# Both layers' weight products placed ahead of the first codes in a graph network kernel

## The edit

VectorE's first memset is split in two, and the dummy products wait for the first part alone. The load of x is issued behind the weights on the queues of SyncE and ScalarE. TensorE transposes the message weights after the first pick, forms both layers' fused weights in banks of their own (6 and 5, 7 and 4), and only then transposes the first codes. Two of the six picks move behind the first codes, and VectorE counts them in batches 1 and 2 of step 0. The x transposes, the first layer's products and its first aggregation stand earlier in steps 0 and 1. The diff, cut where lines only repeat the surroundings:

```diff
--- before.py
+++ after.py
@@ -50,8 +50,8 @@
 MID = 1562.0
 LATE = 19750
 WINDOWS = (0, 5, 1, 2, 3, 4)
-FOUND = (0, 1, 2, 3, 4, 7)
-UBANK = (0, 1, 2, 3, 6)
+FOUND = (0, 1, 2, 3, 0, 1)
+UBANK = (2, 3, 6, 0, 1)
 KW = 126
 WARM = 500
 YW = 2 * H + 1
@@ -306,6 +306,8 @@
...
+            sp.dma_start(X0[0:P, 0:XHALF, :], x.rearrange("(b p) f -> p b f", p=P)[:, 0:XHALF, :]).then_inc(x_in[0], 16)
+
...
             sp.wait_ge(kwin0_in, 2 * 16)
-            sp.dma_start(X0[0:P, 0:XHALF, :], x.rearrange("(b p) f -> p b f", p=P)[:, 0:XHALF, :]).then_inc(x_in[0], 16)
             sp.wait_ge(estart_ready, 1)
...
@@ -505,7 +506,8 @@
             MAGIC = 12582912.0
 
 
-            v.memset(yparts_flat, 1.0).then_inc(yone_ready, 1)
+            v.memset(yparts_flat[:, 0:WARM + 130], 1.0).then_inc(yone_ready, 1)
+            ch.add(v.memset(yparts_flat[:, WARM + 130:], 1.0))
             dve.wait_ge(dst_in, 32)
             ch.done(v.tensor_copy(dst_f[0:P, :], dst_i[0:P, :]))
             dve.wait_ge(rows_set, 4)
@@ -549,7 +551,7 @@
             count(3)
             pointers(1, 3)
             dve.wait_ge(est_t, 1)
-            v.tensor_copy(estart_i[0:1, :], bank(0)[0:1, 0:NS]).then_inc(estart_ready, 1)
+            v.tensor_copy(estart_i[0:1, :], bank(1)[0:1, 0:NS]).then_inc(estart_ready, 1)
 
             def low_codes(j):
 
@@ -579,9 +581,6 @@
             low_codes(slice(0, 1))
             fifths(slice(0, 1))
             high_codes(slice(0, 1), 1)
-            count(4)
-            count(5)
-            pointers(3, 5)
             dve.wait_ge(ewin_in, 16)
             v.tensor_copy(ewin_f[0:P, :], ewin_i[0:P, :]).then_inc(ewin_ready, 1)
             dve.wait_ge(codes_twice, 2)
@@ -637,14 +636,18 @@
                     dve.wait_ge(ewin_t, 1)
                     ch.done(v.tensor_tensor(ecode, bank(5, SC * NS).rearrange("p (c s) -> p s c", c=SC),
                                             sbase.unsqueeze(2).to_broadcast([128, NS, SC]), ALU.subtract))
-                if (0, 3) <= at <= (1, 3):
-                    y_rest(6 * it + i - 3)
-                if at == (0, 5):
+                    count(4)
+                if at == (0, 2):
+                    count(5)
+                    pointers(3, 5)
+                if (0, 1) <= at <= (1, 1):
+                    y_rest(6 * it + i - 1)
+                if at == (1, 1):
                     dve.wait_ge(kwin_in, 8 * 16)
                     low_codes(slice(1, 5))
-                if at == (1, 0):
+                if at == (1, 2):
                     fifths(slice(1, 5))
-                if at == (1, 1):
+                if at == (1, 3):
                     high_codes(slice(1, 5), 4)
                 if at == (2, 3):
                     dve.wait_ge(codes_twice, 4)
@@ -954,6 +957,7 @@
             for r in range(2):
                 act.dma_start(wm_in[r][0:H, :, :], w_msg[r].rearrange("(c p) k -> p c k", p=H)).then_inc(w_in, 16)
                 act.dma_start(bm_in[r], b_msg[r].rearrange("(k o) -> k o", o=1)).then_inc(w_in, 16)
+            act.dma_start(X0[0:P, XHALF:NB, :], x.rearrange("(b p) f -> p b f", p=P)[:, XHALF:NB, :]).then_inc(x_in[1], 16)
             act.wait_ge(w_in, W_LOADS)
             act.wait_ge(consts, 13)
             for r in range(2):
@@ -962,30 +966,31 @@
                 act.wait_ge(wt_ready, r + 1)
                 act.activation(wmt[r], bank(5 + r, 4 * H), ACT.Copy).then_inc(wt_copied, 1)
             act.wait_ge(w0t_ready, 1)
-            act.activation(w0t[:, :], bank(6, H), ACT.Copy)
+            act.activation(w0t[:, :], bank(4, H), ACT.Copy)
             act.wait_ge(w0_zeroed, 1)
             for lo, at in ((0, 0), (H, 2 * H)):
-                act.activation(w0bd[lo:lo + H, at:at + H], bank(6)[lo:lo + H, 0:H], ACT.Copy)
-                ins = act.activation(w0bd[lo:lo + H, at + H:at + 2 * H], bank(6)[lo:lo + H, 0:H], ACT.Copy, scale=LO)
+                act.activation(w0bd[lo:lo + H, at:at + H], bank(4)[lo:lo + H, 0:H], ACT.Copy)
+                ins = act.activation(w0bd[lo:lo + H, at + H:at + 2 * H], bank(4)[lo:lo + H, 0:H], ACT.Copy, scale=LO)
             ins.then_inc(w_done, 1)
 
             def weights(r):
 
                 act.wait_ge(wp_ready, r + 1)
-                act.activation(bias_f[32 * r:32 * r + 3, :], bank(5)[32 * r:32 * r + 3, 3 * H:7 * H], ACT.Copy
+                own, agg_w = ((6, 5), (7, 4))[r]
+                act.activation(bias_f[32 * r:32 * r + 3, :], bank(agg_w)[32 * r:32 * r + 3, 3 * H:7 * H], ACT.Copy
                                ).then_inc(bias_ready, 1)
-                act.activation(w_he[r][:, 0:3 * H], bank(6, 3 * H), ACT.Copy)
+                act.activation(w_he[r][:, 0:3 * H], bank(own, 3 * H), ACT.Copy)
                 act.activation(w_he[r][0:H, 3 * H:4 * H], wh_in[r][0:H, 2 * H:3 * H], ACT.Copy)
-                act.activation(w_ag[r][:, :], bank(5, 3 * H), ACT.Copy, scale=loscale[:, 0:1]).then_inc(w_done, 1)
+                act.activation(w_ag[r][:, :], bank(agg_w, 3 * H), ACT.Copy, scale=loscale[:, 0:1]).then_inc(w_done, 1)
 
             weights(0)
-            act.wait_ge(kwin0_in, 2 * 16)
-            act.dma_start(X0[0:P, XHALF:NB, :], x.rearrange("(b p) f -> p b f", p=P)[:, XHALF:NB, :]).then_inc(x_in[1], 16)
-            for k in range(2):
+            weights(1)
+
+            def first_codes(k):
+
                 act.wait_ge(win_t, k + 1)
-                act.activation(codes[:, 0:P, k, :], bank(k, P).unsqueeze(2).to_broadcast([128, P, 2]), ACT.Copy
+                act.activation(codes[:, 0:P, k, :], bank(2 + k, P).unsqueeze(2).to_broadcast([128, P, 2]), ACT.Copy
                                ).then_inc(codes_twice, 1)
-            weights(1)
 
             def x_back(t):
 
@@ -1049,11 +1054,13 @@
                 for u in range(units):
                     more_codes(it, u)
                     unit(it, u, min(4, ng - 4 * u))
-                    for t in range(NT):
-                        if (it, u) == ((0, 3), (0, 5), (0, 7), (0, 9), (0, 12), (1, 1), (1, 3))[t]:
+                    if (it, u) == (0, 3):
+                        x_back(2)
+                    for t in range(1, NT):
+                        if (it, u) == (0, (1, 3, 5, 7, 9, 12)[t - 1]):
                             y_high(t)
-                    if it == 0 and u in (1, 5, 9, 12):
-                        x_back((1, 5, 9, 12).index(u))
+                    if (it, u) == (0, 5):
+                        x_back(3)
                 edge_sums(it, ns)
 
...
@@ -1123,6 +1130,11 @@
                 last_std(1)
                 last_std(2)
 
+            first_codes(0)
+            x_back(0)
+            first_codes(1)
+            y_high(0)
+            x_back(1)
             act.sem_inc(unit_free, 5)
             act.sem_inc(esum_free, 1)
             for it in range(ITS):
@@ -1148,7 +1160,7 @@
             def warm(n):
 
                 for _ in range(n):
-                    mm(bank(5, WARM), yparts_flat[:, 0:128], yparts_flat[:, 0:WARM], start=True, stop=True)
+                    mm(bank(7, WARM), yparts_flat[:, 0:128], yparts_flat[:, 0:WARM], start=True, stop=True)
 
             def find(n, j):
 
@@ -1159,10 +1171,6 @@
             warm(14)
             pe.wait_ge(pick_ready, 1)
             find(0, 0)
-            warm(8)
-            pe.wait_ge(pick_ready, 2)
-            for n in range(1, 6):
-                find(n, WINDOWS[n])
             pe.wait_ge(consts, 3)
             pe.wait_ge(w_in, W_LOADS)
             for r in range(2):
@@ -1170,31 +1178,33 @@
                     ins = nc.tensor.transpose(bank(5 + r, 4 * H)[:, k * H:(k + 1) * H], wm_in[r][0:H, c, :],
                                               ident[0:H, 0:H])
                 ins.then_inc(wt_ready, 1)
-            pe.wait_ge(ptrs_ready, 2)
-            mm(bank(0)[0:1, 0:NS], ptr_f[0:P, 5:6], ident[0:P, 0:P], start=True, stop=True).then_inc(est_t, 1)
+            nc.tensor.transpose(bank(4, H), w0_in[0:H, :], ident[0:H, 0:H]).then_inc(w0t_ready, 1)
+            warm(6)
+            pe.wait_ge(pick_ready, 2)
+            for n in range(1, 4):
+                find(n, WINDOWS[n])
+            pe.sem_inc(unit_ready, UCREDIT)
+            pe.wait_ge(w_done, 1)
             pe.wait_ge(wt_copied, 2)
-            nc.tensor.transpose(bank(6, H), w0_in[0:H, :], ident[0:H, 0:H]).then_inc(w0t_ready, 1)
-            pe.wait_ge(w_done, 1)
             pe.wait_ge(v_in, V_LOADS)
 
             def weights(r):
 
                 rows = slice(32 * r, 32 * r + 3)
-                if r:
-                    pe.wait_ge(w_done, 2)
+                own, agg_w = ((6, 5), (7, 4))[r]
                 rz, n = slice(0, 2 * H), slice(2 * H, 3 * H)
-                mm(bank(6)[:, rz], wmt[r][:, 0:2 * H], wi_in[r][:, rz], start=True, stop=False)
-                mm(bank(6)[:, rz], ident[0:H, :], wh_in[r][0:H, rz], start=False, stop=True)
-                mm(bank(6)[:, n], wmt[r][:, 0:2 * H], wi_in[r][:, n], start=True, stop=True)
```

(73 more changed lines are left out.)

## The computation

```python
def _L0_gnn_ref(feat, W, src_idx, dst_idx):
    h = feat @ W.T
    s = segment_sum(h[src_idx], dst_idx, 3125)
    cnt = segment_sum(ones, dst_idx, 3125)
    return where(cnt > 0, s / maximum(cnt, 1), 0)

def _L1_gnn_ref(h, e, src, dst, W_msg, b_msg, W_ih, W_hh, b_ih, b_hh):
    for t in range(2):
        msg_in = concatenate([h[dst], h[src], e], axis=1)
        a = msg_in @ W_msg[t] + b_msg[t]
        act = where(has_msg, segment_sum(a, dst, N) / safe_deg, act)
        h = _gru_cell(act, h, W_ih[t], W_hh[t], b_ih[t], b_hh[t])
    return h

x = _layernorm(x + _L0_gnn_ref(x, L0_gnn_W, src, dst))
x = _layernorm(x + _L1_gnn_ref(x, edge_attr_64, src, dst, ...))
```

## Baseline

| what | before |
|---|---|
| median of 3 runs (lowest, highest) | 339.77 us (339.5 to 341.49) |
| the profiled execution's time | 340.62 us |
| its span in the profile | 338.9 us |
| TensorE busy, share of the span | 305.5 us, 90% |
| VectorE busy | 219.6 us, 65% |
| ScalarE busy | 150.0 us, 44% |
| mean granted TensorE clock | 0.917 of full |
| TensorE busy from 76 to 100 us, in the steps | 23.89 of 24.00 us |

### One profiled run, no edit

How to read it: one execution, slowest core, us unless ns; L and a number is a source line. 1 busy time by engine, 2 the same in 40 slices (tenths; PEclk the granted TensorE clock), 3 DMA queues, 4 the chain that set the end, 5 groups by cost and what they waited for, 6 DMA issues and landing times.

```text
span 338.9 us, 8129 instructions
## 1 busy us (share of the span) xinstructions
PE 305.5 (90%) x3024; PEld 239.7 (71%) x3024; DVE 219.6 (65%) x452; ACT 150.0 (44%) x327; POOL 43.6 (13%) x88
## 2 busy tenths in 40 slices
PE   4898798999999999999999969979999999999840
PEld 1445676999999899999999955656666666666630
DVE  5674458479999999999999434355444324444583
ACT  1114335287678647757776736322212211111430
POOL 5485001010111001101110000311011000000001
PEclk9955759599999979999999969999999999999995
DMA  3067212323454333435443000000000000000022
GB/s 88 15 128 179 66 54 77 95 64 100 121 137 114 92 114 110 110 112 141 112 121 108 9 0 2 0 0 2 0 0 1 2 1 2 0 0 2 0 54 46
DMA packets 24626, 20.17 MB, mean 59 GB/s; under 512 B 9723, under 2 KB 23606, under 8 KB 24589
## 3 DMA queue, kind: packets, MB, share of 16 engines
q1 hardware_dynamic: 19919, 14.95, 16.6%
q0 software_dynamic: 2176, 4.06, 4.2%
q10 hardware_dynamic: 2494, 0.65, 1.1%
HBM read 18.83 MB, written 0.80 MB: 58 GB/s over the span
## 4 chain that ended last, share of the span: by engine, by line
PE 76%; DVE 16%; ACT 4%; issue 3%; ACTq 0%; DVEq 0%
PE PS L1263 16%; PE PS L1362 16%; PE PS L1272 11%; PE PS L1224 10%; PE PS L1403 6%; PE PS L1407 4%; DVE work L704 2%; PE PS L1251 2%; DVE rdeg L704 2%; PE PS L1418 2%; PE PS L1151 2%; DVE work L769 2%; PE PS L1392 2%; DVE work L508 1%; DVE work L714 1%
## 5 line engine op out<-in xcount | busy, mean ns | idle before, releaser
L1037 ACT ACTIVATE big<-PS 128x500 f16<-128x500 f32 (+2 forms) x163 | 83.3, 571 | 49.3 <-PE PS L1224 49.1
L1263 PE MATMUL PS<-work 128*64 128x25 f32 x1000 | 70.0, 222 | 0.4 <-DVE work L714 0.4
L1362 PE MATMUL PS<-big,work 125*128 125x500 f16 (+1 forms) x350 | 70.1, 353 | 0.0
L1263 PEld LDWEIGHTS PS<-work 128*64 128x64 f32 x1000 | 64.8, 143 | 6.6 <-issue 1.6
L704 DVE TENSOR_TENSOR work<-rdeg 128x2016 bf16<-128x2016 bf16 (+1 forms) x50 | 62.5, 1267 | 1.5
L1362 PEld LDWEIGHTS PS<-big,work 125*128 125x128 f16 x350 | 32.1, 97 | 32.6 <-issue 1.4
L1272 PE MATMUL PS<-work,big 125*125 125x129 f16 x625 | 44.5, 231 | 0.0
L1272 PEld LDWEIGHTS PS<-work,big 125*125 125x125 f16 x625 | 42.6, 147 | 0.0
L1224 PE MATMUL PS<-work 128*128 128x125 bf16 x424 | 33.1, 224 | 2.2 <-DVE work L704 2.2
L822 DVE TENSOR_TENSOR work<-work,PS 125x256 f32<-125x256 f32 (+1 forms) x14 | 5.5, 392 | 44.8 <-ACT work L1116 44.7
L704 DVE TENSOR_TENSOR rdeg<-rdeg 128x2016 bf16<-128x2016 bf16 (+1 forms) x26 | 30.5, 1172 | 1.8
(11 more groups left out here) (189 smaller groups left out, 293.3 us busy)
## 6 DMA issues: line engine op xcount, KB each, us to landing
work<-in_edge_attr SPq DMA_DIRECT2D x101, 128.0 KB, 2.2
work<-in_edge_attr POOLq DMA_DIRECT2D x24, 128.0 KB, 2.9
out<-work SPq DMA_DIRECT2D x1, 500.0 KB
X<-in_x ACTq DMA_DIRECT2D x1, 406.2 KB
X<-in_x SPq DMA_DIRECT2D x1, 375.0 KB
out<-work SPq DMA_DIRECT2D x1, 250.0 KB
big<-in_dst SPq DMA_DIRECT2D x1, 207.5 KB
big<-in_L_gnn_W_ih SPq DMA_DIRECT2D x2, 96.0 KB
```

Of the source, the lines that this page charges most:

```text
L1037: act.activation(a3_unit(it, u, n), bank(UBANK[(it * SU + u) % 5], n * P).rearrange("p (g s d) -> p s g d", g=n, d=GD), ACT.Copy).then_inc ...
L1263: ins = mm(PS[H:128, 5, s * SD:(s + 1) * SD], ering[:, s, c, :], one_e[:, s, c, :], start=(c == 0), stop=(c == SC - 1))
L1362: ins = mm(bank(S % 2, w), parts[S // NT][0:P, s, :], a3_tile(t, s)[0:P], start=(s == 0), stop=(s == NB - 1))
```

## Timing with the edit

Change in run time: -2.6%.

| what | before | after |
|---|---|---|
| median of 4 runs (lowest, highest) | 339.63 us (338.1 to 341.49) | 330.87 us (329.69 to 331.55) |
| ratio, 95% interval | | 0.9736 (0.9677 to 0.9794) |
| the profiled execution's time | 340.62 us | 331.41 us |
| its span in the profile | 338.9 us | 329.7 us |
| mean granted TensorE clock | 0.917 | 0.946 |

The change makes the kernel 2.6% faster, 8.8 us, 2.3 times what was forecast. TensorE's busy time falls by 11.2 us, yet it runs 3022 matrix products where it ran 3024 (there are 20 dummy products in place of 22). So the same products became shorter, and its idle time rose from 33.4 to 35.4 us.

What follows compares the result with a forecast made beforehand. TensorE was taken to set the pace where the change acts. Work done ahead of 4.3 us, minus a new wait of 1.5, plus about 1 us of idle time gone, gave 3.8 us: 336.0 us, range 331.5 to 340.3 us.

Steps and rivals of the forecast that it cites:

- The fused products of both layers: Before the first adjacency batch: start near 11.5 us, some 4.5 us earlier, and end near 21.5 us at the same clock.
- the unfavourable case: At the start: clock low for longer and x holding up weights; 4 us lost, about 340.5 us, 344 if both severe.
- The codes of the first window: Before the fused products end: these codes are ready and have to wait for TensorE; no size given.
- a danger for the weights: At the start: x, loaded at the same time as the weights, holds these up; part of the slower case, about 340.5 us.
- The first adjacency batch: After the early x work: starts near 27.6 us, as late as before, with ScalarE's weight copies in the way.
- A new wait of about 1.5 us: Before the second adjacency batch: VectorE counts a pick, 0.66 us and small follow-ups, between edge codes and one-hots.
- About 1 us of TensorE's idle time: In steps 0 and 1: about 1 us of idle time goes, counted as a gain.
- The steps behind: After the start: these steps are full on TensorE, so what is won at the start lasts.
- Splitting the memset: At the kernel's start: dummy products start and the first pick comes about 2 us earlier.
- 4 to 4.5 us of TensorE work: Around the first adjacency batch: two x parts and two first-layer products done ahead, the first x part not counted.

## Afterwards

### Why the prediction was right in direction and too small

The main cause of the measured 8.8 us is that TensorE ran at a higher granted clock, in the fused weight products ahead of the first adjacency batch and then in steps 0 and 1; this is some 4 to 5 us. Counting as clock lost the length of a step times one minus its granted clock, the two steps lost 13.3 us before and 6.8 us after, and took 45.6 and 39.6 us, in one profiled execution each (that of before 1.6 us above its median). The kernel before with only its dummy products taken away, in the old order of work, ran step 0 in 20.9 instead of 26.9 us and took 335.3 instead of 339.0 us, with an interval of the ratio (0.9880 to 0.9993) that just leaves out 1. At equal mean clock (0.945), the kernel before took 334.9 us and the changed one 330.9 us (means of two executions each, not taken side by side), so 3.9 us are order and start. That the change raises the clock is clear, as its four executions are at 0.945 to 0.950 and only two of 32 of the kernel before reach 0.945; why it does is not.

Of the edits, two carry the gain. The second layer's weight product, put into TensorE's wait for the first codes, is worth 4.6 us (338.75 and 334.1 us without and with it, both with the x work at its old places), and the earlier x work 3.2 us (334.1 and 330.9 us). Each brings some order and some clock.

The forecast was 336.0 us, 3.8 us less, with a range from 331.5 us; 330.87 us was measured, outside it. That the 3.9 us at equal clock lie next to the forecast 3.8 us is luck: the forecast had nothing from the first batch's start and nothing from step 2 on, where 2.0 and 1.3 us were measured, and all of it from work done ahead in steps 0 and 1. Point by point:

- The fused products of both layers were to start near 11.5 us and to end near 21.5 us at the same clock. They started at 11.21 us. The second half is the step that failed: they ran at the upper level and were over at 17.4 us, 3 us for each layer and not 5.2. The prediction held the clock fixed at the level that it read from the kernel before (0.54 from 15 to 32 us), and let it move only in the unfavourable case. Moving work changes when the clock rises and falls, and here that term was as large as any of the sum: 4 to 5 us that were counted as zero.
- The codes of the first window were to be ready before that and to wait for TensorE. It was the other way round. TensorE waited 3.27 us for the codes, because the second gather of the first window took 7.5 us with x in flight, and 3.5 us before. The three kernels that load x late had this gather in 3.2 to 3.5 us and the six that load it early in 6.5 to 7.7 us, two of the late ones with the gather issued at 12.1 us as in the changed kernel. The contention was named as a danger for the weights, but it hit the gather. The second layer's product filled a part of the wait and 3.27 us of it stayed. With the old places of the x work and that product back behind the codes, the wait is 6.2 us, and the kernel takes 338.75 instead of 334.1 us, no faster than before. So the early load of x seems to have a cost, which the early product hides in part. No run kept x late with both products early, so what it costs or gives in the changed kernel is not known.
- The first adjacency batch was to start near 27.6 us, as late as before. It started at 25.36 us, 2.0 us earlier than before, for the first reason. With all dummy products taken out of the changed kernel the fused products ran at the lower level (0.80 instead of 0.49 us for the pair at the head of the second layer), and the batch came at 28.28 us, near the forecast; that kernel took 332.7 us.
- A new wait of about 1.5 us was to come before the second batch, from a count put between VectorE's edge codes and its one-hots. A wait of 1.18 us was there already, and TensorE now waited 2.22 us, so the count added 1.0 us. The second batch started at 29.75 us, 4.4 us after the first; before, the two were 4.2 us apart.
- About 1 us of TensorE's idle time in steps 0 and 1 was to go. It rose instead, from 5.1 to 7.4 us.
- The steps behind were said to be full on TensorE, so that what is won at the start lasts. This held: from step 2 to the end the kernel takes 264.7 us, 266.0 before.
- Splitting the memset was to bring the first pick about 2 us earlier. It came 2.0 us earlier (7.84 instead of 9.88 us), but no gain from it was measured in the changed kernel: with the memset in one piece that takes 330.7 us (329.25 to 333.07 us in four executions).
- 4 to 4.5 us of TensorE work was to be done ahead: one x part and two first-layer products, at 0.83 and 1.80 us each. At the upper level such a part takes 0.59 us and a product 1.10 us, so 2.8 us of it count there. With the old places of x and the first layer's products put back, the kernel took 334.1 us, 3.2 us more, with 2.4 us more clock lost in steps 0 and 1.

What stays open is why the clock falls where it does. Taking dummies away, adding them and moving the start by 1.2 us each moved the low stretches without a rule that these runs could settle: after both weight products had been run, the clock fell at 17.4 us in a wait of 3.3 us, but with that wait filled it fell in step 0, at 29.5 us, in the one execution that was profiled (its slowest). The 1.3 us from step 2 on belong to the new step order (266.0 or 266.1 us in every kernel with the old one, 264.7 to 265.2 us in three of four with the new one; the fourth has one more low stretch, from 216 to 220 us), and what in it brings them was not isolated.

### What to carry to other kernels

Before an order of work is costed, read the granted clock of each stretch and price the work at both levels; where a busy TensorE runs at 0.5 to 0.6 in the stretch that the change touches, the clock can be the largest unknown of the sum, and the range has to hold its full return. Put work that depends on nothing into the wait for a gather, and look at what a load that is moved ahead will be in flight with. Compare a program only with several executions of itself at their granted clocks, since one kernel here ranged over 7.6 us without a line changed.

### What the runs showed of the hardware

- The same program on one core took 333.96 to 341.58 us, with mean granted clocks of 0.940 and 0.917 in these two executions (0.945 at the most, in two of 334.8 and 334.95 us). The Trainium skill, "TensorE: Matmul & The Clock Gate", section "What's actually happening", calls the clock's phase at kernel start run-variable; that one program differs from run to run agrees with this, here by 2.3% of its time. No run here shows the phase itself, nor in which part of the kernel the executions differ.
- Dummy products did not help the kernel before: without its 22 dummies it took 335.3 us and with them 339.0 us (ratio 0.9937, interval 0.9880 to 0.9993). In the changed kernel the dummies are worth 1.8 us (332.7 us without its 20). Keeping TensorE busy ahead of the work moved the low stretches, and did not remove them.
- At the head of a profile the granted clock can read 1.00 while products take their time at the lower level: in the kernel before without its dummies 8 adjacency products took 1.00 us at 26.98 us and 0.61 us at 39.19 us, and the column reads 1.00 for both. The durations decide there, not the column.
- A gather of 125 rows took 3.2 to 3.5 us in the three kernels that load x late, and 6.5 to 7.7 us in the six that have the 781 KB of x in flight beside it. The Trainium skill, "DMA: Bandwidth & Descriptors", section "Rules for kernel authors", says that two transfers to disjoint halves of the partitions still share the same DMA engines. A slower gather beside x is in line with such sharing, though no run here shows which engines either of them used.
